# The exchange of row and chunk around a triangular solve, on VectorE in place of DMAs through DRAM

## The diff under test

The two trips through DRAM are gone. `at_g` is exchanged into a new tile `a_own` by one VectorE transpose of 32x32 blocks, and `tt_s` back into `at_g` by a second one. A block is 32 partitions (2 heads by 16 positions) by 32 columns (2 halves by 16 chunks, 16 columns apart); so a partition now owns two matrices of another choice of head and chunk than before, and beta comes in with 4 DMAs per batch in place of 1. The steps `move_a` and `move_t` leave the list of steps, and `solve2` is given 6 in place of 4 as its lateness. With that `order()` gives another list.

```diff
@@ ATTENTION
-             ("P0", 1.7, 0), ("P1", 1.7, 0), ("P2", 1.7, 1), ("P3", 1.7, 3), ("move_a", 0, 4),
-             ("solve0", 0, 4), ("solve1", 0, 1), ("solve2", 0, 4), ("move_t", 0, 8), ("tile_t", 0, 2.5),
+             ("P0", 1.7, 0), ("P1", 1.7, 0), ("P2", 1.7, 1), ("P3", 1.7, 3),
+             ("solve0", 0, 4), ("solve1", 0, 1), ("solve2", 0, 6), ("tile_t", 0, 2.5),
@@ SyncE, step()
-                    sp.dma_start(binst[x][:, :], scr_b[b].rearrange("h (i e) -> (h i) e", i=16)).then_inc(s_binst[x], 16)
-                if name == "move_a":
-                    sp.wait_ge(s_at[x], 4 * (n + 1))
-                    sp.dma_start(scr_a[b], at_g[x][:, :]).then_inc(s_adram[x], 16)
-                    sp.wait_ge(s_adram[x], 16 * (n + 1))
-                    for h, r in heads():
-                        sp.dma_start(at_g[x][r, :].rearrange("i (t e) -> i t e", t=C),
-                                     scr_a[b, r, :].rearrange("t (i e) -> i t e", i=16)).then_inc(s_ain[x], 16)
-                if name == "move_t":
-                    sp.wait_ge(s_tt[x], n + 1)
-                    sp.dma_start(scr_t[b], tt_s[x][:, :]).then_inc(s_tdram[x], 16)
-                    sp.wait_ge(s_tdram[x], 16 * (n + 1))
-                    for h, r in heads():
-                        sp.dma_start(at_g[x][r, :].rearrange("p (i e) -> p i e", i=16),
-                                     scr_t[b, r, :].rearrange("i (j e) -> j i e", j=C)).then_inc(s_tcp[x], 16)
+                    for q in range(HH // 2):
+                        sp.dma_start(binst[x][32 * q:32 * q + 32, :].rearrange("p (g j) -> p g j", g=2),
+                                     scr_b[b, 2 * q:2 * q + 2, :].rearrange("g (p j) -> p g j", j=C)).then_inc(s_binst[x], 16)
@@ ScalarE, step()
-                    act.wait_ge(s_tcp[x], 128 * (n + 1))
+                    act.wait_ge(s_turned[x], n + 1)
@@ VectorE, solve()
-                a_t = at_g[x][:, :].rearrange("p (s c t) -> p s c t", s=C, c=CLO)
+                a_t = a_own[x][:, :].rearrange("p (s c t) -> p s c t", s=C, c=CLO)
...
-                        dve.wait_ge(s_ain[x], 128 * (n + 1))
+                        dve.wait_ge(s_at[x], 4 * (n + 1))
+                        link(dve.transpose(a_own[x][:, :].rearrange("p (s g t) -> p t g s", s=C, g=CLO),
+                                           at_g[x][:, :].rearrange("p (h c t) -> p t h c", h=2, c=NC)))
...
-                        dve.nop().then_inc(s_tt[x], 1)
+                        dve.transpose(at_g[x][:, :].rearrange("p (h c t) -> p t h c", h=2, c=NC),
+                                      tt_s[x][:, :].rearrange("p (j g t) -> p t g j", j=C, g=CLO)).then_inc(s_turned[x], 1)
```

More of the change, by code:

```diff
@@ L258, in decoder_layer @@
         half_blocks = 2 * P * 2 * NC
-        tiles = []
+        tiles, a_own = [], []
         for x in range(2):
             tiles.append([sb_of_layer(f"tiles{x}_{k}", [P, 2, NC, HT, DH]) for k in range(4)])
-            if 4 * 2 * NC * TP < half_blocks:
-                sb_of_layer(f"pad_a{x}", [P, half_blocks - 4 * 2 * NC * TP])
+            a_own.append(sb_of_layer(f"a_own{x}", [P, BL]))
+            sb_of_layer(f"pad_a{x}", [P, half_blocks - 4 * 2 * NC * TP - BL])
         arena_s = sb_of_layer("arena_s", [P, 8 * GT_])
@@ L414, in decoder_layer @@
         s_at = sems("s_at")
[L415 to L416 removed]
         s_kc = sems("s_kc")
         s_vc = sems("s_vc")
[L419 to L421 removed]
+        s_turned = sems("s_turned")
         s_uv = sems("s_uv")
@@ L478, in read @@
                 sp.wait_ge(s_full[b_], n + 1)
-            def heads():
-                for h in range(HH):
-                    yield h, slice(DH * h, DH * h + DH)
             def step(name, b):
```

9 lines of the change are left out of this document (1 added, 8 removed).

## The program it belongs to

```python
def step(S, inp):
    qt, kt, vt, bt = inp
    v_pred = jnp.einsum('bhk,bhkv->bhv', kt, S)
    delta = (vt - v_pred) * bt[..., None]
    S = S + kt[..., None] * delta[:, :, None, :]
    ot = jnp.einsum('bhk,bhkv->bhv', qt, S)
    return (S, ot)
S0 = jnp.zeros(q.shape[:2] + (q.shape[-1], v.shape[-1]), q.dtype)
_, o = jax.lax.scan(step, S0, xs)
```

## The kernel as it stood

| | us |
|---|---|
| three runs, median (lowest, highest) | 664.37 (662.49, 664.68) |
| the profiled execution, its own time | 661.15 |
| its span | 659.4 |
| TensorE busy | 453.7 |
| VectorE busy | 371.7 |
| ScalarE busy | 235.4 |
| GpSimd busy | 188.2 |

### One profiled run, no edit

How to read it: one execution, slowest core, us unless ns; L and a number is a source line. 1 busy time by engine, 2 the same in 40 slices (tenths; PEclk the granted TensorE clock), 3 DMA queues, 4 the chain that set the end, 5 groups by cost and what they waited for, 6 DMA issues and landing times.

```text
span 659.4 us, 18772 instructions
## 1 busy us (share of the span) xinstructions
PE 453.7 (69%) x8414; PEld 316.8 (48%) x8414; DVE 371.7 (56%) x576; ACT 235.4 (36%) x425; POOL 188.2 (29%) x100
## 2 busy tenths in 40 slices
PE   5555338845856785883775453454798899999994
PEld 2323214512433452441563352443577777778883
DVE  2553677789837597788825552211465565353334
ACT  3445534422512655631445321124244322122220
POOL 2000023522621453551000000008444563333441
PEclk9676767975978798885877655655798999899998
DMA  8001010101000000101000015302300000000000
GB/s 261 2 1 30 5 31 21 21 1 33 2 4 3 3 0 3 31 8 33 3 3 3 19 20 168 105 3 84 119 1 1 0 1 1 1 32 1 1 1 32
DMA packets 27963, 18.07 MB, mean 27 GB/s; under 512 B 19873, under 2 KB 25835, under 8 KB 27627
## 3 DMA queue, kind: packets, MB, share of 16 engines
q1 hardware_dynamic: 27723, 16.84, 8.7%
...
## 4 chain that ended last, share of the span: by engine, by line
PE 36%; DVE 34%; ACT 12%; issue 10%; POOL 3%; DMA 2%; SPq 1%; DVEq 1%; POOLq 0%; ACTq 0%
PE bank L634 8%; DVE arena_h L1281 7%; PE bank L624 5%; DVE tmp_o L1326 5%; PE bank L838 3%; DVE arena_h L1290 3%; DVE tt_s L1327 3%; PE bank L833 2%; PE bank L813 2%; PE bank L834 2%; PE bank L814 2%; PE bank L815 2%; POOL hg_lo L561 2%; PE bank L658 2%; DVE hg_hi L1488 2%
## 5 line engine op out<-in xcount | busy, mean ns | idle before, releaser
L540 POOL TENSOR_TENSOR arena_s<-du,bsb 128x1024 f32<-128x1024 f32 x32 | 87.3, 2730 | 216.9 <-ACT bsb L960 186.1
L561 POOL TENSOR_TENSOR hg_lo<-vkp,hg_hi 128x512 fp32r<-128x512 f32 x50 | 69.0, 1380 | 92.1 <-DVE hg_hi L1488 92.1
L1281 DVE TENSOR_TENSOR_SCAN arena_h<-arena_s 128x1024 f32<-128x1024 f32 x32 | 80.6, 2517 | 9.1 <-POOL arena_s L540 6.6
L624 PE MATMUL bank<-arena_h,const 128*128 128x512 f32 x128 | 79.0, 750 | 2.9 <-DVEq L1292 2.9
L1484 DVE TENSOR_TENSOR vkp<-vkp,bank 128x512 f32<-128x512 f32 x50 | 34.4, 687 | 73.4 <-ACT vkp L1121 72.7
L1121 ACT ACTIVATE vkp<-bank,b 128x512 f32<-128x512 f32 x50 | 34.3, 686 | 110.2 <-PE bank L815 109.9
L634 PE MATMUL bank<-vkp,tiles 32*32 32x32 f32 (+1 forms) x3072 | 37.5, 200 | 28.6 <-issue 15.5
L547 POOL TENSOR_TENSOR w_lo<-w,w_hi 128x3200 fp32r<-128x3200 f32 x2 | 13.8, 6938 | 139.1 <-ACT w_hi L1059 139.1
L634 PEld LDWEIGHTS bank<-vkp,tiles 32*32 32x32 f32 x3072 | 34.3, 119 | 36.4 <-issue 21.6
L834 PE MATMUL bank<-w_lo,hg_hi 128*128 128x256 f32 x200 | 51.1, 287 | 0.0
L969 ACT ACTIVATE arena_s<-delta,negA 128x510 f32<-128x510 f32 x64 | 42.3, 711 | 16.9 <-DVEq L1282 16.9
...
## 6 DMA issues: line engine op xcount, KB each, us to landing
...
```

Of the source, the lines that this page charges most:

```text
L540: pool.tensor_tensor(dBu[:, i % 2, :].rearrange("p (e t) -> p e t", e=2), du[:, :, GT_ * th:GT_ * th + GT_], bsb[:, i % 2, :].unsqueeze(1) ...
L561: pool.tensor_tensor(hg_lo[i % 2][:, :], hrel[:, i % 2, :], hg_hi[i % 2][:, :], ALU.subtract).then_inc(s_hglo, 1)
L624: mm = pe.matmul(o[:, :], ident, hC[i % 2][:, GT_ * et:GT_ * et + GT_], start=(n == 0), stop=(n == DS - 1))
L1281: link(dve.tensor_tensor_scan(hst, dA[:, i % 2, :], dBu[:, i % 2, :], 0.0, ALU.mult, ALU.add))
```

## Measured

New time over old: 0.9878, so faster.

The change takes 655.6 us (median of 4 runs, 653.24 to 657.3), the kernel before 663.5 on the same chip: ratio 0.9878, 95% interval 0.9841 to 0.9915. The same kernel once more, beside later experiments, gave 655.62. The forecast was 655, so it is faster by about what was said. The profiled execution has a span of 653.7 us where before had 659.4. One of e4's runs, 668.68 us, was a slow one and is left out of e4's numbers.

A forecast was written before the change was run, and what follows sets the result against it. The prediction took the kernel to be bound by engines waiting for each other. Profiled 661.15 us + 6.9 + 1.5 - 5.8 - 11.9 gave 651.9, or a median of 655 with the 3.2 us offset; range 647 to 662.

The forecast's parts named there:

- What bounds the kernel: Engines waiting for each other; the exchanges' DMA waits lie on the path only in batch 3, 8.43 + 7.37 = 15.8 us.
- The new operation: One transpose on VectorE: 1.0 us, between 0.71 and 1.37 with both sides paying for strides; 1.15 with semaphore, 2.3 a batch.
- Batches 0 to 2, +6.9: DMA waits there are hidden, so removing them gives nothing; the transposes in the solves pass fully, 3 x 2.3 us.
- End of the loop: Around the last scan and y_out: UW1 and H of batch 2 now stand ahead, ln no longer does; +1.5 us.
- Behind the loop: From the end of y_out to batch 3's q product: H and UW1 leave, ln enters, table loads move; -5.8 us.
- Batch 3: From q's product to the spread of T: waits go, transposes and gates come in; 44.3 to 32.4 us, -11.9.
- The wait that takes over: Rival: in batch 3 O1 of batch 2 ends late and TensorE takes over the wait; gain shrinks to 3, 661; chance 0.09.
- Costed at nothing: Beta's 4 loads for 1, SyncE's 18 fewer DMAs a batch, and w1's earlier load were given no cost or gain.
- The sum: 661.15 + 6.9 + 1.5 - 5.8 - 11.9 = 651.9 us, -9.3; median 655, keeping the 3.2 us from profiled execution to median.
- The list decides, and nothing is left: Rival: VectorE's waits for TensorE in the loop grow with batch 0's steps packed tighter; 662.4 to 666 us, chance 0.08.
- The full gain: Rival: transposes cost 0.71, the loop absorbs most, or the list or TensorE's clock helps; 650.6 down to 646, chance 0.15.
- The strided walk: Rival: strides on both sides make a transpose take 2.3 us (no gain) or 3 us (671 us, slower); chance 0.08.

The follow-up runs named there:

- e4: The change with the first transpose of each batch made three times into the same tile, 8 more in all: 664.47 us, ratio 1.0012.
- e1: The change's transposes with the old list of steps, the move steps left in as empty ones: 653.62 us, ratio 0.9878.
- e2: The change's list of steps, but the exchanges go by DMA through DRAM as before: 666.5 us, ratio 1.0053.
- e7: The change with 14 forms of the 128x512 transpose appended, elements 1 to 16 apart: 0.71 us plain, one strided side 0.33 to 0.39 more.
- e3: The change with b and ssk of batch 1 put back ahead of batch 0's solve1 and q behind it: 653.53 us, ratio 0.9844.
- e11: The kernel before, DMAs kept, with gates1 to gates7 moved behind batch 3's solve and split into its recurrence: 662.15 us, ratio 0.999.
- e6: The change with the old list up to the last y_out, gates1 to gates7 behind batch 3's solve, split behind its recurrence: 653.73 us, ratio 0.9881.
- e10: e3 with gates1 to gates7 moved behind batch 3's solve and split into the middle of its recurrence: 652.02 us, ratio 0.9828.

## Afterwards

### Why the prediction was right, and where it was not

- **What bounds the kernel: right.** The two waits of batch 3 are gone, and the gain is in that stretch. With either list the transposes are worth 8 to 12 us (e1, e2). Of the 11.7 us that the stretch from q's product to the spread lost, the new list alone would take 3.9 (e2: 40.3), the transposes alone 10.6 (e1: 33.7).
- **The new operation: right in size, wrong in its make-up.** 1.0 us taken, 1.09 and 1.07 measured. The 0.2 us counted for the semaphore ahead of the first are not there: it starts 0.03 us after the clearing ends, and the product 0.03 us after it. A price for each strided side is refuted by e7: the first side costs what the prediction had for one, the second next to nothing.
- **Batches 0 to 2, +6.9: the step that failed is the one on batch 0**, "the first scan is behind it all the same", priced at the two transposes, 2.3. It measured +7.4, of which 0.5 lies ahead of the solve. What I left out is in the list: `ssk` of batch 1 went behind the solve of batch 0, so TensorE got the bank for q late, and VectorE waited for q's norm ahead of the scan. e3 shows it and takes 3.3 to 3.8 us back at that place. The rest of the term, 4.6 and 0.7 for `UW1` up to the last scan, measured 5.4. Whether the transposes or the list take it can't be told: the list alone makes that stage 7 us longer (e2, 225.7 us, against 218.5 before and 218.8 in e11), and with the transposes and the same order in the loop it is 222.2 to 227.1 in six executions. In the sum over the whole kernel more transposes do pass, nearly or wholly (e4).
- **End of the loop: undersized.** From the last scan to the end of `y_out` I had +0.8 (1.5 less `UW1`), measured +1.7, and +1.1 to +3.7 over all executions with this order; VectorE waits 3.79 and 0.96 us for TensorE's sums behind `H` (timeline of VectorE, below). All in all `y_out` ended 14.6 us later where 8.4 was forecast, of which 5.1 is batch 0's.
- **Behind the loop: right.** 38.8 us became 32.7 (forecast 33.0), and that the list alone does this is in e2: 32.3.
- **Batch 3: right.** 44.3 became 32.6 (forecast 32.4). The solve still ends last, by 1.35 us (forecast about 1). The wait that takes over is the one that was named: with the old list, and as soon as the solve comes earlier (e1, e6, e10), `O1` of batch 2 holds the spread.
- **Costed at nothing: holds.** No row shows a wait for beta, and the load of `w1` is issued at 400.77, 4 us earlier, with no one waiting for it before or after.
- **Not in the forecast: 2.5 us behind the spread of T**, 253.0 to 250.5. It goes with the list and not with the operation: the old list has 253.0 with the DMAs and 252.6 with the transposes (e1), the new one 250.9 with the DMAs (e2) and 250.5 and 250.7 with the transposes. What in the list does it stays open; the kernels whose order differs there have 249.8 to 254.3.
- **The sum.** -9.3 was forecast; the medians of the change and of before give -7.9, the profiled executions -5.7. That 655 was met within a us is partly luck: 6 us too little ahead of `y_out` stand against the 2.5 behind, and against profiled executions that lie differently to their medians (661.15 against 664.4 before, 655.5 against 655.6 after).
- **The rivals.** "The list decides, and nothing is left" is half true: the list costs 3.5 us where the exchange is by DMA (e2) and gives nothing where it is by transpose (e1), but the operation's gain stays. The full gain did not come, since little or nothing of the transposes is absorbed and the clock stayed low: `UW`'s 128 products behind the spread took 1.86 us (timeline of TensorE, below), as 1.93 before. The strided walk cost 0.38 us and not 1.6.

The rows of the change named in this list, VectorE at the last `y_out` and TensorE behind the spread of T in batch 3:
```profile
335.45 0.75 DVE L1280 SCALAR_TENSOR_TENSOR u<-u,dskip,bank 128x512 f32<-128x512 f32 x1 [3.79 <-PE bank L602]
337.16 0.75 DVE L1280 SCALAR_TENSOR_TENSOR u<-u,dskip,bank 128x512 f32<-128x512 f32 x1 [0.96 <-PE bank L602]
...
404.60 1.86 PE L612 MATMUL bank<-vkp,tiles 32*32 32x32 f32 x128 [0.49 <-ACT tiles L952]
```
